# Two attentions in one kernel: 64-row tiles on TensorE, three banks in turn for everything beside the scores, and the second attention's sums taken by columns of ones

**Trace summary.** One profiled execution on the slowest core, in us unless ns is written; L12 is line 12 of the kernel. 1 busy time (PEld: TensorE's weight loads), 2 busy tenths in 40 slices (PEclk: granted clock), 3 DMA queues, 4 the chain that ended last, 5 costly groups with the idle time before them and its releaser, 6 DMA issues. The chain is left out here.

```text
span 3120.7 us, 40610 instructions; the slowest of 8 cores (3116.7 to 3120.7 us)
## 1 busy us (share of the span) xinstructions
PE 2885.5 (92%) x13591; PEld 882.2 (28%) x13591; DVE 2952.2 (95%) x4395; ACT 1506.4 (48%) x1658; POOL 2339.3 (75%) x1411
## 2 busy tenths in 40 slices
PE   6999999999999999999996778999999999999986
PEld 2222222222222222222224422222222222222224
DVE  7999999999999999999968779999999999999995
ACT  4444444444444444444452254555555555555563
POOL 1677777777777777777784607998988998988993
PEclk9999999999999999999997999999999999999996
DMA  1000000000000000000000000000000000000000
GB/s 52 1 1 1 1 1 1 1 1 1 1 1 1 1 1 1 1 1 1 1 1 2 1 0 1 1 1 1 1 1 1 1 1 1 1 1 1 1 1 8
DMA packets 1537, 7.25 MB, mean 2 GB/s; under 512 B 304, under 2 KB 688, under 8 KB 1200
## 3 DMA queue, kind: packets, MB, share of 16 engines
q1 hardware_dynamic: 1040, 3.00, 0.3%
q10 hardware_dynamic: 288, 1.67, 0.2%
HBM read 4.03 MB, written 0.59 MB: 1 GB/s over the span
## 5 line engine op out<-in xcount | busy, mean ns | idle before, releaser
L673 ACT ACTIVATE probs<-ps 128x1024 f32<-128x1024 f32 x1296 | 1300.8, 1022 | 1257.0 <-PE ps L975 812.5
L521 POOL TENSOR_TENSOR acc<-acc,probs 128x760 f32<-128x760 f32 (+2 forms) x576 | 985.1, 1710 | 258.1 <-ACT probs L673 242.5
L1478 DVE TENSOR_TENSOR acc<-acc,probs 128x264 f32<-128x264 f32 (+2 forms) x1224 | 1125.4, 919 | 30.2 <-ACT probs L673 23.8
L521 POOL TENSOR_TENSOR acc_odd<-acc_odd,probs 128x760 f32<-128x760 f32 (+2 forms) x576 | 1016.3, 1764 | 182.0 <-ACT probs L673 180.2
L1495 DVE TENSOR_REDUCE mxp_all<-ps 128x1 f32<-128x512 f32 x1224 | 783.4, 678 | 25.7 <-PE ps L966 23.3
L1593 DVE TENSOR_REDUCE mxp_all<-ps 128x1 f32<-128x512 f32 x1224 | 779.0, 677 | 2.7 <-PE ps L1090 2.1
L986 PE MATMUL ps<-probs,arena 128*64 128x512 f32 x2592 | 698.1, 617 | 0.0
L1090 PE MATMUL ps<-arena,QA 128*128 128x512 f16 x1224 | 445.7, 389 | 91.3 <-DVE mxp_all L1593 79.3
L975 PE MATMUL ps<-QA,arena 128*128 128x512 f16 x1296 | 393.1, 385 | 0.0
L975 PE MATMUL ps<-QB,arena 128*128 128x512 f16 x1296 | 386.4, 380 | 0.0
L1098 PE MATMUL ps<-QA,arena 128*128 128x512 f16 x1296 | 371.3, 383 | 5.9 <-ACT probs L673 4.9
(11 more groups left out here) (186 smaller groups left out, 1597.9 us busy)
## 6 DMA issues: line engine op xcount, KB each, us to landing
X<-image SPq DMA_DIRECT2D x3, 768.0 KB, 14.5
par<-params ACTq DMA_DIRECT2D x1, 1264.5 KB, 14.7
out_dram<-arena SPq DMA_DIRECT2D x4, 144.0 KB, 2.0
par<-params ACTq DMA_DIRECT2D x1, 362.5 KB, 8.3
arena<-X SPq DMA_DIRECT2D x2, 24.0 KB, 2.1
```

Source lines behind the costliest of these rows:

```text
L521: pool.tensor_tensor(sums, probs[:, (n - 2) % SLOTS, cols_here] if p < 4 else sums, probs[:, n % SLOTS, cols_here], ALU.add).then_inc(acc_ ...
L673: act.activation(probs[:, n % SLOTS, :], S[n % 2], ACT.Exp).then_inc(probs_ready, 1)
L1478: dve.tensor_tensor(acc[:, cg % 2, cols_here], so_far, probs[:, n % SLOTS, cols_here], ALU.add).then_inc(acc_v, 2 if p == 1 else 1)
```

**Old kernel.**

| what | before |
|---|---|
| time, median of 3 runs | 3123.09 us |
| time of the profiled execution | 3122.71 us |
| its span, slowest core | 3120.7 us (cores 3116.7 to 3120.7) |
| PE, TensorE matmul, busy | 2885.5 us, 92% |
| DVE, VectorE, busy | 2952.2 us, 95% |
| POOL, GpSimd, busy | 2339.3 us, 75% |
| ACT, ScalarE, busy | 1506.4 us, 48% |
| exponentials, both attentions | 1296 of 1022 ns mean |

**Reference program.**

```python
# layer 0: theta, phi, g have 64 channels
f = jnp.einsum('bnc,bcm->bnm', theta_x, phi_x)
attn = jax.nn.softmax(f, axis=-1)
y = jnp.einsum('bnm,bmc->bnc', attn, g_x)
# w_y = conv1x1(y), batch norm
return w_y + x
...
# layer 2: f, g have 8 channels, h has 32
s = jnp.einsum('bki,bkj->bij', f, g)
A = jax.nn.softmax(s, axis=-1)
o = jnp.einsum('bcj,bij->bci', h, A)
# o = Wv o + bv
return gamma * o + x
```

**Modification.**

- Keys lie in SBUF by image half: partitions 0 to 63 hold the keys of the upper half, 64 to 127 those of the lower (`KH` the fp16 value, `KL` the remainder in the first attention). Every score and maximum product has 64 rows, and its partner on the other 64 rows is issued right behind it. In the first attention a tile has four products of 64 rows (high by high, low by high, high by low, shift), where it had two of 128; in the second one of 64 rows, where it had one of 128.
- Maxima, query projection, shift row, denominators, reciprocals and output projection take the banks 4, 5 and 7 in turn. Their order is computed ahead, and each waits until the bank's last user is done.
- In the first attention TensorE works on two pairs of key tiles at a time. GpSimd adds 592 of 1024 columns where it added 760, and VectorE the other 432 where it added 264.
- In the second attention the value tile is 64 columns wide, with 32 columns of ones, so that the value product gives the denominators too; VectorE and GpSimd add no `probs` there. Two value tiles stand side by side in the array where four of 32 columns stood.
- Denominators of the first attention come by query on the partitions, so that their reciprocal has 4 columns where it had two parts of 128. ScalarE copies the spread reciprocals, adds the bias in both attentions, and rounds the maxima in the first.

The diff, cut to its core:

```diff
-GCOLS = (760, 592)
+GCOLS = 592
...
+RING = (4, 5, 7)
...
+def ring_places():
+    places, newest, maxima, turn = {}, [None] * len(RING), [0] * len(RING), 0
+    for key in ring_order():
+        at_end = key[0] in ("den", "spread", "out") and key[1] % LCH == LCH - 1
+        b = len(RING) - 1 if at_end else turn % len(RING)
+        turn += 1
+        if key[0] == "max":
+            maxima[b] += 1
+        places[key] = b, newest[b], maxima[b]
+        newest[b] = key
+    return places
...
-                act.wait_ge(acc_v, n + 1)
-                act.wait_ge(acc_g, n + 1)
+                if n < LCH * PAIRS + SLOTS:
+                    act.wait_ge(acc_v, n + 1)
+                    act.wait_ge(acc_g, n + 1)
                 act.activation(probs[:, n % SLOTS, :], S[n % 2], ACT.Exp).then_inc(probs_ready, 1)
...
+                def scale_maxima(cg):
+                    act.wait_ge(mx_ready, cg)
+                    act.activation(mx16[:, :], mx[:, :], ACT.Copy, scale=1.0 / SHIFT_SCALE).then_inc(max_final, 1)
...
+            def max_row(cg):
                 pe.wait_ge(max_final, cg + 1)
-                for qt in halves(parts):
-                    mm = pe.matmul(MROW[att][:, qt * P:(qt + 1) * P], mx16[:, qt:qt + 1], ident16[:, :], start=True, stop=True)
-                if parts.stop == 2:
-                    mm.then_inc(mrow_ready, 1)
+                bank = claim("row", cg)
+                for qt in range(QT):
+                    for i in range(HV):
...
             def first_pass(att):
...
+            def maxima(cg, p):
+                for to, v in steps_at(cg, p):
+                    if v == 0:
+                        pe.wait_ge(q_ready, to + 1)
+                    kc, qt = divmod(v, QT)
+                    for e in range(HV):
+                        bank = claim("max", to, v, e)
+                        pe.matmul(bank, QA[side(e), to % QBUF, qt * P:(qt + 1) * P], KH[side(e), at(kc * QC, QC)], start=True,
+                                  stop=True).then_inc(max_ready[ring["max", to, v, e][0]], 1)
+            def values(cg, p):
+                pe.wait_ge(probs_ready, cg * PAIRS + p + 3)
+                if p == 0:
+                    wait(pe, o_taken, cg)
+                for t in range(2):
+                    mm = pe.matmul(OB[side(t), :], VX[:, 2 * p + t, :], probs[:, (cg * PAIRS + p) % SLOTS, t * QC:(t + 1) * QC],
+                                   start=p == 0, stop=p == PAIRS - 1)
+                mm.then_inc(pv_done, 1)
+            def project_out(cg):
...
                 def scores(cg, p):
                     pe.wait_ge(probs_ready, cg * PAIRS + p + 1)
-                    for keys, queries in ((KA, QA), (KB, QB)):
+                    tile = at(p * KT, KT)
+                    products = ((KH[:, tile], QA[:, cg % QBUF, :]), (KL[:, tile], QA[:, cg % QBUF, :]),
+                                (KH[:, tile], QB[:, cg % QBUF, :]), (KS, QS[:, cg % HV, :]))
+                    for n, (keys, queries) in enumerate(products):
                         for t in range(2):
-                            mm = pe.matmul(ps[:, 2 * (p % 2) + t, :], keys[:, at((2 * p + t) * KT, KT)],
-                                           queries[:, cg % HV, :], start=keys is KA, stop=keys is KB)
+                            mm = pe.matmul(ps[:, 2 * (p % 2) + t, :], keys[side(t), :], queries[side(t), :],
+                                           start=n == 0, stop=n == 3)
                     mm.then_inc(scores_ready, 1)
...
                     pe.wait_ge(dsum_ready, cg + 2)
-                    wait(pe, scaled, cg)
-                    for i in range(2):
-                        mm = pe.matmul(XB[C * i:C * i + C, 0:QC // 2], ones[:, 0:C], dsum[:, i * QC // 2:(i + 1) * QC // 2],
-                                       start=True, stop=True)
+                    bank = claim("den", cg)
+                    for qt in range(QT):
+                        for i in range(HV):
+                            mm = pe.matmul(bank[side(i), qt:qt + 1], dsum[:, qt * P + C * i:qt * P + C * i + C], ones[:, 0:1],
+                                           start=True, stop=True)
                     mm.then_inc(d_ready, 1)
...
+                    for p in range(0, PAIRS, 2):
+                        if p == QUERIES_AT and cg < LCH - 2:
+                            project_queries(0, cg + 2)
+                        maxima(cg, p)
+                        if p + 2 < PAIRS:
+                            scores(cg, p + 2)
+                            scores(cg, p + 3)
+                        elif not last:
+                            pe.wait_ge(shift_ready, cg + 2)
+                            scores(cg + 1, 0)
+                            scores(cg + 1, 1)
+                        maxima(cg, p + 1)
                         values(cg, p)
-                        if p == 2 * GP and not first:
-                            denominators(cg - 1)
-                    p = PAIRS - GP
-                    scores(cg, p + 1)
-                    maxima(last_units()[:2])
-                    values(cg, p)
...
                 def scores(cg, p):
                     pe.wait_ge(probs_ready, cg * PAIRS + p + 1)
                     for t in range(2):
-                        mm = pe.matmul(ps[:, 2 * (p % 2) + t, :], KA[:, at((2 * p + t) * KT, KT)], QA[:, cg % QBUF, :],
+                        mm = pe.matmul(ps[:, 2 * (p % 2) + t, :], KH[side(t), at(p * KT, KT)], QA[side(t), cg % QBUF, :],
                                        start=True, stop=True)
                     mm.then_inc(scores_ready, 1)
-                def values(cg, first):
-                    pe.wait_ge(probs_ready, cg * PAIRS + first + 4)
-                    if first == 0:
-                        wait(pe, o_taken, cg)
-                    for p in (first, first + 1):
-                        for t in range(2):
-                            mm = pe.matmul(OB[rows_of(2 * (p % 2) + t), :], VX[:, 2 * p + t, 0:HEADS[1]],
-                                           probs[:, (cg * PAIRS + p) % SLOTS, t * QC:(t + 1) * QC], start=first == 0,
-                                           stop=first == PAIRS - 2)
-                    mm.then_inc(pv_done, 2)
...
+                def denominators(cg):
                     pe.wait_ge(o_taken, cg + 1)
-                    b = cg % HV
-                    for i in parts:
-                        columns = slice(i * QC // 2, (i + 1) * QC // 2)
-                        mm = pe.matmul(XB[C * b:C * b + C, columns], wt("wv"), osb[:, columns], start=True, stop=True)
-                    if parts.stop == 2:
-                        mm.then_inc(proj_out, 1)
-                def part_at(p, places):
-                    i = places.index(p)
...
-                        units_first = p % 2
-                        if units_first:
-                            maxima(cg, p)
                         if p + 1 < PAIRS:
                             scores(cg, p + 1)
                         elif not last:
                             pe.wait_ge(shift_ready, cg + 2)
                             scores(cg + 1, 0)
-                        if not units_first:
-                            maxima(cg, p)
-                        if p % 2 == 0 and (p > 0 or not first):
-                            values(cg - (p == 0), (p - 2) % PAIRS)
+                        if p == QUERIES_AT and cg < 2 * LCH - 2:
+                            project_queries(1, cg + 2)
+                        maxima(cg, p)
+                        if p > 0 or not first:
+                            values(cg - (p == 0), (p - 1) % PAIRS)
                         if not first:
-                            if p in DENOMINATOR_AT:
-                                denominators(cg - 1, part_at(p, DENOMINATOR_AT))
-                            if p in SPREAD_AT:
-                                spread_reciprocals(cg - 1, part_at(p, SPREAD_AT))
-                            if p in OUT_AT:
-                                project_out(cg - 1, part_at(p, OUT_AT))
-                        if p in PROJECT_AT and cg < 2 * LCH - 2:
-                            project_queries(1, cg + 2, scaled, cg, part_at(p, PROJECT_AT))
-                        if p in ROW_AT and not last:
-                            pe.wait_ge(q_ready, min(cg + 3, 2 * LCH))
-                            wait(pe, scaled, cg)
-                            max_row(1, cg + 1, part_at(p, ROW_AT))
...
+            def take_max(cg, v):
+                kc, qt = divmod(v, QT)
+                for e in range(HV):
+                    b, _, n = ring["max", cg, v, e]
+                    dve.wait_ge(max_ready[b], n)
+                    dve.tensor_reduce(mxp[:, cg % 2, qt, at(HV * kc + e, 1)], bank_of("max", cg, v, e), AX.X,
+                                      ALU.max).then_inc(max_taken[b], 1)
...
+                for to, v in steps_at(cg, p - 1):
+                    if v == MXC - 1:
+                        final_max(to)
```

(103 more changed lines are left out.)

509 lines of the change are left out of this document (199 added, 310 removed).

**Forecast.** TensorE was taken to bound the first attention, VectorE the second until its adds go, then TensorE. Savings of 194, 181 and 10 us gave 3123 - 385 = 2738 us; predicted 2740 us, range 2610 to 2890 us.

**After the run.** New time over old: 0.8992, so faster.

The kernel after took 2807.82 and 2808.13 us, where the kernel before took 3122.53 and 3123.09 us; the ratio is 0.8992, with a 95% interval of 0.8953 to 0.903. In two further runs of the kernel after one die had a lower granted clock (0.85 to 0.89) and the time was longer, which lifts the median of all four to 2933.74 us, above the forecast's range of 2610 to 2890 us; such runs are left out of everything here. The forecast of 2740 us was 68 us too low; 2808 us lies within its range. The gain is 315 us where 385 us were forecast.

The account below looks back on a forecast made before the run.

Parts of the forecast that it names:

- TensorE sets the pace of the first attention, VectorE's 98% busy time doesn't: First attention: TensorE bounds a pair with 0.97 us scores, 0.32 us maxima, about 1.0 us values; VectorE mostly waits for GpSimd.
- 64-row score products run side by side in twos, so eight cost what four of 128 rows cost: First attention's scores: 64-row products pair up on opposite row halves as the maxima do, so eight cost what four did.
- Had they not overlapped: First attention's scores: no overlap loses some 0.6 us a pair or 390 us, ending near 3330 us; slower by over 2%: 0.05.
- The gain lies in the changes between full rows, half rows and half columns, two in three of which go: First attention, TensorE: time lies in three switches a pair; dropping two in three takes 2.29 us to 2.05 us.
- 0.24 us for two changes: First attention, TensorE: estimated saving a pair for two switches in three, taken off 2.29 us.
- The means of a pair, 2.12 us in the first attention and 1.56 us in the second: Both attentions: time of a pair with a chunk's small work included, 2.12 us in the first and 1.56 us in the second.
- Scores and maxima about 0.5 us and values 1.0 us in the second attention: Second attention, TensorE: values double to 1.0 us a pair, scores and maxima shrink to about 0.5 us together.
- The adds hold the second attention: Second attention: VectorE sets the pace, 410.0 us maxima and 203.9 us adds in 600 us; without adds 1.26 us a pair.
- The 10 us from the projections of keys: Projections of keys: may give 10 us more.
- 194 and 181 us for the attentions: Savings over 648 pairs each: 0.30 us a pair, 194 us, in the first attention; 0.28 us, 181 us, in the second.

**Why the prediction was right in kind and 68 us too low.**

The main cause of the gain in the first attention is that TensorE changes the shape of its products less often: one change a pair of key tiles where there were three, which took the steady turn from 2.30 to 2.065 us a pair with the same products. In the second attention it is that VectorE is freed of the adds, while 64-row products make room on TensorE for wider value products; the turn of a pair is now 1.545 us, where the mean was 1.84 us. The first attention went from 1554.3 to 1402.4 us, the second from 1199.7 to 1064.8 us, 287 of 315 us together.

- *TensorE sets the pace of the first attention, VectorE's 98% busy time doesn't: right.* With only the split of the sums moved from 760 and 264 to 592 and 432 columns, the kernel before took the same time (ratio 0.9983, 0.9938 to 1.0027). In the kernel after, the old split cost 7 us of 2808.
- *64-row score products run side by side in twos, so eight cost what four of 128 rows cost: right.* Pairs of them start every 0.21 to 0.22 us. Had they not overlapped, the time would have been near 3330 us by the forecast.
- *The gain lies in the changes between full rows, half rows and half columns, two in three of which go: right.* With the same products, a pair took 2.30 us with three changes, 2.20 us with two and 2.065 us with one; the forecast had 2.05 us for the last. Its 0.24 us for two changes came without a working; 0.235 us was measured. Working on one pair at a time again, which is one change a pair more, cost the kernel after 73 to 77 us. Full rows were not put back into the first attention; put back for the scores of the second, they cost 0.11 us a pair in a change of shape.
- *The means of a pair, 2.12 us in the first attention and 1.56 us in the second, with 0.07 and 0.06 us of small work in them: this is the step that failed.* Small work is what TensorE does once a chunk beside the turns: query projection, shift row, denominators, reciprocals and output projection, with their waits. The means were 2.18 and 1.646 us. The forecast took its gain in the first attention from 2.42 us, which holds this work, and then put it at 0.07 us a pair without a row for it. The kernel before showed it: 2.42 us mean less 2.30 us for a turn is 0.12 us, and the change left it at 2.18 - 2.065 = 0.12 us. In the second attention it is 0.10 us. Against the forecast that is 0.05 and 0.04 us a pair, 32 and 26 us over 648 pairs each.
- *Scores and maxima about 0.5 us and values 1.0 us in the second attention: 0.045 us too low.* The turn was 1.545 us, 0.53 + 1.01, as the change from half rows to half columns and back is paid in every pair there. That is 29 us: the forecast counted changes in one attention and left them out in the other. The turn of the first attention, 2.065 instead of 2.05 us, is 10 us more.
- *The adds hold the second attention: right, and worth more than forecast.* With the adds put back, the kernel took 3011.25 us, 203 us more, and a pair 1.97 us, so the smaller tiles and wider values without the end of the adds are slower than the 1.84 us before. With full-row scores put back instead, the kernel took 3002.91 us, a turn 1.87 us and the mean of a pair 1.95 us, also above 1.84 us. Each of the two leaves one engine at its limit, VectorE in the one and TensorE in the other; together they gave 135 us. Each is one run.
- *The 10 us from the projections of keys: 10.6 us up to the first exponential.* That they come from these projections wasn't tried. The stretch between the attentions gave another 4.1 us and the end of the kernel 13.2 us, with no term in the sum.

The terms add up. The sum had 194 and 181 us for the attentions and they gave 152 and 135 us. In the first, small work (32 us) and the turn (10 us) make the 42 us. In the second, they make 26 + 29 = 55 us; some 9 us of that come back, mostly because the mean before was 1199.7/648 = 1.851 us over the whole attention and the forecast took 1.84 us. These 88 us were partly hidden by luck, as the stages without a term gave 17 us.

**What to carry to other kernels.**

Lay TensorE's work out by the starts of its products, subtract columns divided by clock, and look at what is left: it stands where row and column tiling change, 0.10 to 0.16 us each time here, and grouping the products of two pairs by shape halves the number of changes. When an engine looks full, look for waits inside its instructions before calling it the limit: the same length for 264 and 432 columns was such a wait. Where two engines are both near their limit, moving work off one gained nothing here until the other had been given room; and the small work of a chunk must be measured as the mean of a pair less the steady turn (0.12 us before and after here), and not assumed to shrink with the rest.

**What the runs showed of the hardware.**

- 64-row products on the two row halves run side by side also when four are accumulated into one bank in a row: one step of two every 0.21 to 0.22 us, at a granted clock of 1.00.
- A change between half rows and half columns and back cost 0.26 to 0.29 us for each round in four places: the kernel after in either attention, the kernel with one pair at a time, and the one with the second maxima between the values. A change from full to half rows cost 0.10 to 0.12 us. Eight value products took 1.86 to 1.87 us before products of half rows, fp32 or fp16, and 1.77 us before fp16 products of their own shape.
- A VectorE add over two SBUF inputs that met a running GpSimd add ended 0.47 us after it for 432 columns and 0.29 us after it for 264, and such adds took 1148 and 1136 ns on the mean; with one pair at a time, where GpSimd's add was nearly or quite over when VectorE's began, the mean for 432 columns was 648 ns.
